# One block for the layer: the expert tiles follow the last score tile, with 28 result buffers

## What was changed

The separate blocks go: everything is in one function with one block. The 160 expert tiles of both groups form one loop that follows the last score tile on every engine. The stages of the last half and the second routing, which stood after the score tiles and before the experts, are called between the expert tiles at fixed places (`ring_beside`), with their PSUM bank taken from `pv_ps`. The second group's rows are sent from tile 38 on, two token tiles after every second result. The result ring has 28 buffers instead of 4; the token numbers are copied into the result buffer by VectorE, so a row buffer is free once its tile is scaled. GpSimd keeps at most four result writes open. Three shares of the first group's sends move by one or two steps, and the experts' weights are loaded in other pieces. The on-chip buffers of the experts lie in memory of the attention that is done by then. Cut to its core:

```diff
-SENDS = ((), range(0, 4)), (range(4, 7), range(7, 11)), (range(11, 14), range(14, 20))
+SENDS = ((), range(0, 4)), (range(4, 8), range(8, 12)), (range(12, 16), range(16, 20))
+XRING, YRING, LOADED, UP, DOWN = 12, 28, 8, 1, 3
+SEND_FROM, SEND_EVERY = 38, 2
+RESULTS = 4
...
+def ring_beside(i):
+    c = HALVES - 1
+    if i == 1:
+        yield "heads", 2 * c
+    if i == 2:
+        yield "heads", 2 * c + 1
+    if i == 6:
+        yield "back", c
+    if i == 8:
+        yield "proj", c
+    if i == 17:
+        yield "norm", c
+    if i == 19:
+        yield "logit", c
+    if i in (27, 28):
+        yield "count", 2 + (i == 28)
+    if i in (29, 30):
+        yield "rank", 2 + (i == 30)
...
# SyncE
+            def load_rows(n):
+                if n == 0:
+                    sp.wait_ge(pv_done, (HALVES - 2) * STEPS)
+                    for q in range(STAGED):
+                        sp.wait_ge(scattered[q], 16 * 2 * PER * len(range(q, SENT, STAGED)))
+                if n == slots[0]:
+                    sp.wait_ge(late_sent, 16 * 2 * SEND_LATE)
+                if n >= XRING:
+                    sp.wait_ge(xr_turned, n - XRING + 1)
+                    sp.wait_ge(y_scaled, 2 * (n - XRING + 1))
...
+            for n in range(EXPERT_TILES):
+                load_rows(n)
...
+                at = n - (slots[0] + XRING + 18)
+                if at >= 0 and at % 3 == 0 and at // 3 < OWN:
+                    load_results(at // 3)
...
+            for c in range(OWN, HALVES):
+                load_last_results(c)
+            for c in range(stored, HALVES):
+                store_out(c)
# GpSimd
+            def send_result(n):
+                if n >= Y_SEMS:
+                    pool.wait_ge(y_sent[n % Y_SEMS], 16 * (n // Y_SEMS))
+                pool.wait_ge(y_scaled, 2 * (n + 1))
+                pool.indirect_dma_start(t.ytok_dram[:, :], ...
+            add_bias(HALVES - 1)
+            for n in range(EXPERT_TILES):
+                if n == 3:
+                    add_attention(HALVES - 1)
+                if n == 7:
+                    normalise_again(HALVES - 1)
...
+                if n >= SEND_FROM and (n - SEND_FROM) % SEND_EVERY == 0:
+                    for i in range(PER):
+                        tile = (n - SEND_FROM) // SEND_EVERY * PER + i
+                        if tile < SEND_LATE:
+                            send_late(tile)
+                send_result(n)
# TensorE
-            for stage, a in ring_last():
-                beside(stage, a)
+            values(HALVES - 1, STEPS - 1)
...
+            for i in range(EXPERT_TILES + DOWN):
+                if i % LOADED == LOADED // 2 and i + LOADED // 2 < EXPERT_TILES:
+                    load_expert_numbers(i + LOADED // 2)
+                if 0 <= i - UP < EXPERT_TILES:
+                    up(i - UP)
+                if i < EXPERT_TILES:
+                    turn_rows(i)
+                if 0 <= i - DOWN < EXPERT_TILES:
+                    down(i - DOWN)
+                if 0 <= i - 2 < EXPERT_TILES:
+                    turn_hidden(i - 2)
+                for stage, a in ring_beside(i):
+                    beside(stage, a)
# VectorE
-            for _ in route(1):
-                pass
-            gates(1)
+            for i in range(EXPERT_TILES + DOWN):
+                if 0 <= i - UP < EXPERT_TILES:
+                    multiply(i - UP)
+                if 0 <= i - DOWN < EXPERT_TILES:
+                    scale_y(i - DOWN)
+                if i == 4:
+                    row_sums(HALVES - 1)
+                    divide(HALVES - 1)
...
+                if 23 <= i <= 25 or i >= 30:
+                    next(routing, None)
...
-        experts(nc, t, groups[0], groups[1], None)
-        experts(nc, t, groups[1], None, groups[0])
-        finish(nc, t, groups[1])
+        layer(nc, t, x, adj, wq, wk, wv, wo, bo, gate_w, gate_b, w1, w2, w3, out, groups)
```

More of the change, by code:

```diff
@@ L136, in __init__ @@
         self.first["neg", 0] = len(self.first)
-        for n in range(HALVES + 1):
+        for n in range(HALVES):
             for u in range(U2):
-                if n < HALVES:
-                    self.ring["score", n, u] = len(self.ring)
+                self.ring["score", n, u] = len(self.ring)
                 for m, i in first_pass_at(n, u):
@@ L146, in __init__ @@
                     self.ring[key] = len(self.ring)
-        for key in ring_last():
-            self.ring[key] = len(self.ring)
+        self.loop = len(self.ring)
+        for i in range(U2):
+            for key in ring_beside(i):
+                self.ring[key] = len(self.ring)
     def through(self, *key):
@@ L294, in attention @@
         pv_ps = ps("pv_ps", [P, HALF])
+        h_ps = [s1_ps[:, 0, p * HALF:(p + 1) * HALF] for p in range(2)]
+        t_ps = [s1_ps[:, 1, p * HALF:p * HALF + HID] for p in range(2)]
+        x_ps, y_ps = st_ps[:, 0, 0:P], [st_ps[:, 1 + p, 0:D] for p in range(2)]
         consts_done, pad_done, sel_step, sel_placed = sem("consts_done"), sem("pad_done"), sem("sel_step"), sem("sel_placed")
@@ L316, in attention @@
         scattered = [sem(f"scattered{s}") for s in range(STAGED)]
-        gate_step, labelled = sem("gate_step"), sem("labelled")
+        gate_step, labelled, expert_known = sem("gate_step"), sem("labelled"), sem("expert_known")
+        weights_loaded, late_loaded, late_labelled, late_sent = sem("weights_loaded"), sem("late_loaded"), sem("late_labelled"), sem("late_sent")
+        xr_loaded = [sem(f"xr_loaded{r}") for r in range(XRING)]
+        xr_turned, xrT_done = sem("xr_turned"), sem("xrT_done")
+        h_done, silu_done, hidden_done = sem("h_done"), sem("silu_done"), sem("hidden_done")
+        turned, hT_done, y_done, y_scaled = sem("turned"), sem("hT_done"), sem("y_done"), sem("y_scaled")
+        y_sent = [sem(f"y_sent{r}") for r in range(Y_SEMS)]
+        results_loaded = [sem(f"results_loaded{r}") for r in range(RESULTS)]
+        last_loaded = [sem(f"last_loaded{r}") for r in range(2 * groups[1].graphs)]
+        summed, out_stored = two("summed"), sem("out_stored")
+        slots = [g.slot_tiles for g in groups]
+        EXPERT_TILES = sum(slots)
+        OWN = 2 * groups[0].graphs
         CONSTS, ROUTE_CONSTS = 6, 5
@@ L395, in load_staged, with load_experts @@
                         .then_inc(staged_loaded[s % STAGED], 16)
-            def load_experts(k):
-                sp.wait_ge(ring_done, order.through("score", HALVES - 3 + 2 * k, U2 - 1))
+            def load_experts(first, count, half):
+                sp.wait_ge(ring_done, order.through("score", half, U2 - 1))
                 for w, src in enumerate((w1, w2)):
[L402 to L407, removed]
+                    sp.dma_start(w12[:, first:first + count, w * HID:(w + 1) * HID],
+                                 src[first:first + count].rearrange("e d h -> d e h")).then_inc(weights_loaded, 16)
@@ new lines, in load_last_weights @@
+            def load_last_weights():
+                for k in range(KH):
+                    sp.dma_start(w3_sb[:, :, k, :], w3.rearrange("e (k p) d -> k p e d", p=P)[k]).then_inc(weights_loaded, 16)
+            def load_rows(n):
+                k = n >= slots[0]
+                r = n % XRING
+                if n == 0:
[7 more added lines that the diff above has]
+                    sp.wait_ge(y_scaled, 2 * (n - XRING + 1))
+                rows = groups[k].xs_dram.rearrange("(t p) c -> t p c", p=P)
+                sp.dma_start(x_in[:, r, :], rows[n - k * slots[0]]).then_inc(xr_loaded[r], 16)
@@ new lines, in load_late, with results_of, load_results @@
+            def load_late(c):
+                sp.wait_ge(xn2_stored, 16 * (c + 1))
+                for j in range(2):
+                    at = QPH * (c - OWN)
+                    sp.dma_start(late[:, at:at + QPH, j, 0:D], t.xn_dram[c]).then_inc(late_loaded, 16)
+            def results_of(c, j):
+                return t.ytok_dram[j * TOKENS + c * HALF:j * TOKENS + (c + 1) * HALF, :].rearrange("(q p) d -> p q d", p=P)
+            def load_results(c):
+                if c == 0:
+                    for r in range(Y_SEMS):
+                        sp.wait_ge(y_sent[r], 16 * (slots[0] // Y_SEMS))
+                if c >= RESULTS:
+                    sp.wait_ge(summed[1], c - RESULTS + 1)
+                for j in range(2):
+                    sp.dma_start(results[:, c % RESULTS, j, :, :], results_of(c, j)).then_inc(results_loaded[c % RESULTS], 16)
@@ new lines, in load_last_results, with store_out @@
+            def load_last_results(c):
+                if c == OWN:
+                    sp.wait_ge(y_done, EXPERT_TILES)
+                    for r in range(Y_SEMS):
+                        sp.wait_ge(y_sent[r], 16 * (EXPERT_TILES // Y_SEMS))
+                for j in range(2):
+                    sp.dma_start(last_results[:, c - OWN, j, :, :], results_of(c, j)).then_inc(last_loaded[c - OWN], 16)
+            def store_out(c):
+                sp.wait_ge(summed[1], c + 1)
```

(203 more changed lines are left out.)

257 lines of the change are left out of this document (57 added, 200 removed).

## The program it belongs to

```python
x = x + attention(layernorm(x), adj)        # 8 heads of 16, softmax over the neighbours, then Wo and bo

def ffn(x, gate_w, gate_b, w1, w2, w3):     # x: (8, 1024, 128), normalised again
    probs = softmax(x @ gate_w + gate_b)    # 16 experts
    top_probs, top_idx = top_k(probs, 2)
    top_probs = top_probs / sum(top_probs)
    hidden = silu(x @ w1[e]) * (x @ w2[e])  # 128 -> 256
    expert_out = hidden @ w3[e]             # 256 -> 128
    return sum over the two experts of top_probs * expert_out

x = x + ffn(layernorm(x), ...)
```

## The kernel as it stood

| | |
|---|---|
| time, median of 3 runs (lowest to highest) | 1606.77 us (1605.37 to 1609.07) |
| the profiled execution: its time, its span | 1610.79 us, 1609.0 us |
| busy: TensorE, its weight loads | 1394.8 us (87%), 758.8 us (47%) |
| busy: VectorE, ScalarE, GpSimd | 924.7 us (57%), 841.0 us (52%), 783.1 us (49%) |

### Its profile

The page is one execution under the profiler, slowest core; times in us unless marked ns, Lnnn a source line. Parts: engine busy times, 40 slices in busy tenths (PEclk is TensorE's granted clock), DMA queues, the critical chain, the costliest instruction groups (busy, mean ns, idle before and its releaser), DMA issues. The chain is left out here.

```text
span 1609.0 us, 29753 instructions
## 1 busy us (share of the span) xinstructions
PE 1394.8 (87%) x10472; PEld 758.8 (47%) x10472; DVE 924.7 (57%) x2100; ACT 841.0 (52%) x1710; POOL 783.1 (49%) x694
## 2 busy tenths in 40 slices
PE   3369999999999999999999999999944677988882
PEld 2024555555455455545555554455522444655551
DVE  5387766766676576767667677876114222333543
ACT  5015666666566566656656665666722333444441
POOL 5332644372375337237435533346770777553552
PEclk8579999999999999999999999999976999998996
DMA  4889218116113612712441180152233223216334
GB/s 136 148 296 191 67 59 132 34 60 93 60 62 64 106 34 73 106 34 63 84 92 40 60 121 32 33 169 74 74 115 102 76 76 77 75 49 188 103 91 119
DMA packets 132801, 147.47 MB, mean 92 GB/s; under 512 B 13170, under 2 KB 99841, under 8 KB 132656
## 3 DMA queue, kind: packets, MB, share of 16 engines
q1 hardware_dynamic: 123440, 128.63, 34.7%
q0 software_dynamic: 9216, 16.94, 3.1%
HBM read 96.98 MB, written 50.63 MB: 92 GB/s over the span
## 5 line engine op out<-in xcount | busy, mean ns | idle before, releaser
L884 DVE CUSTOM_DVE_ANT_0 dump<-s_ps,mask 128x1024 bf16<-128x1024 f32 x512 | 621.4, 1224 | 302.0 <-PE s_ps L636 223.9
L787 ACT ACTIVATE probs<-st_ps 128x512 f32<-128x512 f32 x1024 | 579.2, 597 | 349.0 <-PE st_ps L609 349.0
L493 POOL TENSOR_SCALAR mask<-adj_in 128x1024 bf16<-128x1024 int32 x64 | 232.3, 3630 | 452.1 <-issue 246.6
L609 PEld LDWEIGHTS st_ps<-identb,mask 128*128 128x128 bf16 x4096 | 318.4, 98 | 176.1 <-issue 12.9
L609 PE MATMUL st_ps<-identb,mask 128*128 128x128 bf16 x4096 | 399.5, 220 | 0.0
L605 PE MATMUL st_ps<-qpack,kpack 120*128 120x512 bf16 x1024 | 395.1, 386 | 2.5 <-issue 2.5
L636 PE MATMUL s_ps<-kpack,qpack 96*128 96x512 bf16 x1024 | 315.7, 391 | 51.2 <-DVE rowmax L884 26.4
L623 PE MATMUL pv_ps<-probs,vbuf 128*32 128x512 f32 x2048 | 276.6, 608 | 0.0
L1214 POOL DMA_INDIRECT ytok_dram<-y,x_in x160 | 160.3, 1002 | 137.0 <-DVE y L1335 85.1
L605 PEld LDWEIGHTS st_ps<-qpack,kpack 120*128 120x128 bf16 x1024 | 99.1, 97 | 265.9 <-ACT probs L787 191.5
L1260 PE MATMUL h_ps<-qpack,xT 128*128 x320 | 176.9, 636 | 4.5 <-ACT xT L1299 2.3
(11 more groups left out here) (122 smaller groups left out, 1141.1 us busy)
## 6 DMA issues: line engine op xcount, KB each, us to landing
adj_in<-in_adj_dram SPq DMA_DIRECT2D x64, 512.0 KB, 3.7
parts_dram<-area SPq DMA_DIRECT2D x32, 384.0 KB, 2.6
qpack<-parts_dram SPq DMA_DIRECT2D x48, 256.0 KB, 9.2
kpack<-parts_dram SPq DMA_DIRECT2D x48, 256.0 KB, 19.5
x_in<-xs_dram SPq DMA_DIRECT2D x160, 65.0 KB, 2.1
y_rows<-ytok_dram SPq DMA_DIRECT2D x32, 256.0 KB, 4.3
xs_dram<-wide SPq DMA_DIRECT2D x1, 6240.0 KB, 19.2
adj_in<-xn_dram SPq DMA_DIRECT2D x40, 128.0 KB
```

What stands on the lines that cost most here:

```text
L493: nc.gpsimd.tensor_scalar(mask[:, n % MASKS, q, :], adj_in[:, tile % ADJ_RING, :], 0.0, MASKED, ALU.is_le, ALU.mult).then_inc(mask_done, 1)
L609: last = nc.tensor.matmul(out[:, qt * P:(qt + 1) * P], mask[:, n % MASKS, qt, kt * P:(kt + 1) * P], t.identb[:, :], start=False, stop=(qt ...
L787: nc.scalar.activation(probs[:, u % P_RING, :], src, ACT.Exp, scale=SCALE).then_inc(drained, 1)
L884: nc.vector.tensor_tensor_reduce(out=dump[:, k % 2, :], in0=s1_ps[:, k % S1_SLOTS, :], in1=mask[:, n % MASKS, qt, :], scale=1.0, scalar=-3e38,
```

## Timing with the edit

New time over old: 0.957, so faster.

| | before | after |
|---|---|---|
| time, median | 1606.99 us (4 runs, 1605.37 to 1609.07) | 1538.20 us (4 runs, 1536.64 to 1541.53) |
| ratio to before | | 0.957 (95% interval 0.955 to 0.960) |
| the profiled execution: its span | 1609.0 us | 1539.8 us |
| last score tile's values end | 1178.3 us | 1192.1 us |
| first expert tile starts | 1226.3 us | 1200.2 us |

The account below looks back on a forecast made before the run. The prediction took TensorE's 1.68 us per expert tile as the loop's main bound, with GpSimd catching up after its sends. Start at 1188 us plus a 307 us loop gives 1495, plus 24 is 1519 span, about 1517 time; range 1499 to 1547.

Parts of the forecast that it names:

- GpSimd holds the first expert tiles, and a larger ring lets it fall behind and catch up: Expert tiles, during the sends: 28 buffers let GpSimd fall behind (72 writes, 91 us, against 85 us) and catch up later.
- 5 us had been counted for this: Expert loop: the allowance for the sends, 5 us of the 307 us.
- The stages go between the tiles and the gap before the experts closes: Between score and expert tiles: the 48 us chain of small stages moves between expert tiles, taking off 38 us.
- The last send ends at 1184 us and the expert tiles start at 1188 us: Before the expert tiles: four send steps of about 5.4 us instead of six follow the last normalisation; start 1188 instead of 1226.3.
- The expert loop takes 307 us: All 160 expert tiles: 270 us at TensorE's 1.68 us each, plus 7, 10, 10, 5 and 5 us of smaller terms.
- the stages (10): Expert loop: 10 us added for the stages put between the expert tiles.
- VectorE's routing steps (10): Expert loop: 10 us added for steps of VectorE that hold up a tile.
- The end is 4 us shorter: After the last result write: the end takes 26 us, of which 4 are given back without a block change.
- The way to the other side: Expert loop: GpSimd or in-order waits hold all 160 tiles at 2.39 us, 382 us, ending about 1610 us; slower had chance 0.02.

## Review

### Why the prediction was right, and where it was off

The kernel became 69 us faster, from 1607.0 to 1538.2 us. The main cause is the ring of 28 result buffers, which lets TensorE go on with expert tiles while GpSimd is behind with its sends: with the ring alone put back to 4 buffers the kernel took 1578.5 us, 40.3 more. The second is the overlap of the last half's stages and the second routing with the expert tiles: with these alone put back in front of the tiles it took 1557.6 us, 19.4 more. With both put back it took 1591.6 us, 14 less than the kernel before beside it. In the traces of these two, 4.6 us of it lie between GpSimd's last send and VectorE's first product, 3.8 in the expert tiles and 5.5 at the end. What each of them is due to no run shows: the wait of 10.1 us for a row tile at the change between the two expert blocks is gone, but the additions of the first group's results wait for their loads instead, 24.5 us in all.

Forecast were 1517 us and a gain of 90. Point by point:

- *GpSimd holds the first expert tiles, and a larger ring lets it fall behind and catch up.* Right. During its sends GpSimd issued an indirect DMA each 1.27 us with either ring. While it sends the second group there are three of them to an expert tile, 3.8 us, and TensorE needs 1.7 us for a tile. In the same 100 us of sends TensorE did 485 instructions with 28 buffers and 285 with 4, and GpSimd 78 and 80. For the 61st tile GpSimd's write of the result began 52 us after VectorE had begun to scale it, for the 133rd 2 us: GpSimd fell behind and caught up. The ring was full only from about 1362 to 1374 us, and TensorE waited 3.5 us for it there; 5 us had been counted for this. The Trainium skill, in "Perfetto Trace Analysis", section What "DMA-bound" means, lists as a bound of its own an issuing engine whose track is solid with DMA slices, and says that this window is the making of descriptors and not the movement of data. The trace agrees on the bound: GpSimd's track was 75.5 of 100 us busy, a gap of mostly 0.30 us behind each of its 78 instructions fills the rest, and the DMA engines' share was 0.31.
- *The stages go between the tiles and the gap before the experts closes.* Right in kind: the wait before the first expert tile fell from 47.9 us (from the last score tile's values) to 8.1.
- *The last send ends at 1184 us and the expert tiles start at 1188 us.* Wrong by 12 us: the last send was issued at 1195.9 and the first tile started at 1200.2 us. This is the step that failed first. It counted the two send steps that the new split takes away behind the normalisation of the last half but one, some 10.5 us, and let that normalisation start where it had been. But the split only moves these steps in front of it, on the same engine: GpSimd came to the bias and the normalisation at 1163.0 us where it had been 1149.6, the total of its work is the same, and the score tiles ended 13.8 us later behind it: VectorE's statistics waited 10.7 us for GpSimd's addition where they had waited 3.8, and TensorE 4.8 us for the normalised rows where it had not waited. Nothing of this shows in the time. With the old split alone put back, the score tiles ended 14 us sooner, the experts started at 1198.2 us, and the kernel took 1536.3 us, the same within the spread of the runs. GpSimd's last send sets the start of the experts, and this order of the sends did not bring it forward.
- *The expert loop takes 307 us.* It took 316.7. The terms for the stages (10) and for VectorE's routing steps (10) were too large: the stages' matmuls take about 4.5 us by their starts in the timeline, and with the stages and the routing in front the time from VectorE's first product to the last matmul was only 6.2 us shorter. A term was missing: the additions of the first group's results. Each of the ten waited for a load that SyncE had begun to issue only 3.5 to 6 us before the addition could start, 25.0 us of waiting in all, in VectorE's queue ahead of the next product, and TensorE waited 16.1 us for products behind them, with a granted clock of 0.93 in that stretch. Moving only these additions six tiles later brought the kernel to 1516.5 us, 21.7 less, and the loop in its trace to 293.9 us, 22.8 less. In the kernel before, the loads of all ten halves had been issued by 1475 us, ahead of the first addition at 1486.7 us, into a buffer that held them all; the change put a ring of four in its place and kept each addition close behind its load. The forecast had no term for this. About 14 us counted too much and 23 not counted make 9 of the 10 us by which the loop was off.
- *The end is 4 us shorter.* It was 5.2 us shorter, from the last matmul to the end of the span: the first final load follows the last result write after 2.2 us in place of 8.4. The forecast had given back 4.
- *The way to the other side: all 160 tiles go at 2.39 us, to about 1610 us.* It did not come: the tiles took 1.98 us each on average. The sum was also too high: 382 us from the forecast start at 1188, with the 24 us of the end, give 1594 us.

The two misses, 12 us at the start and 10 in the loop, less 1 at the end, are the 21 us by which the forecast was too low. The agreement of 1516.5 us with the forecast's 1517, once the additions are moved, is chance: the start is still 12 us late there, and the loop of 293.9 us is 13 shorter than was counted.

### What to carry to other kernels

Ask first which engine sets the pace of a stretch, and count its instructions: a deeper ring of buffers before it does not make it faster (78 and 80 instructions here), but it lets the others run ahead while it is slow, and pays if it can catch up later, as here with one DMA of 1.27 us to a tile of 1.7 us after the sends. A wait that is moved into a pipelined loop can hold everything behind it in that queue, as the ten additions did here, so leave as many steps between a load and its use as the buffers allow. When work is moved ahead on an engine whose end sets the path, ask what it delays there: here the four-step split delayed a normalisation and brought the last send no sooner.

### What the runs showed of the hardware

An indirect DMA of 128 rows costs GpSimd mostly 0.96 to 0.99 us, and back to back the next follows after 0.30 us, also when 48 sends and the result writes alternate. The row of such a DMA ends before the engine that waits for it goes on:

```profile
1369.33 0.98 POOL L728 DMA_INDIRECT ytok_dram<-room  x1 [0.30 <-issue]
...
1371.69 0.35 DVE L1398 TENSOR_SCALAR room<-st_ps,hold 128x128 f32<-128x128 f32 x1 [5.71 <-DMA ytok_dram<-room]
```

This write shows 0.98 us, and VectorE, which waited for it with the ring full, went on 2.36 us after its start. For the five writes it waited for, this was 2.25 to 2.51 us. The Trainium skill says of this, in "Perfetto Trace Analysis", section DMA Instruction — SWDGE (GPSIMD), that the end which the profiler shows is that of the descriptors' generation and not of the movement. The trace agrees in so far as VectorE went on 1.4 us after the row's end; what GpSimd does in the row it does not show.

Short waits of TensorE cost more than themselves here. In the stretch with the ten additions, waits of up to 3.9 us stood between the matmuls and the granted clock was 0.93 on the mean, so for part of it at the lower of the two levels of 1.2 and 2.4 GHz; without these waits it was 1.00, the upper one. With the additions moved, TensorE's waits for the products, in all its matmuls, fell from 17.7 to 1.7 us, and the loop in the same two traces by 22.8 us. The lower clock fits the rest, which no run took apart.
